# The last group's rows ahead of its shared expert in both routings, and six groups summed in the second expert stage

## The chip, the cores and the metric

The kernel runs on one core of a Trainium2 chip. Five engines work side by side, each on its own queue of instructions: TensorE (PE, with its weight loads PEld), VectorE (DVE), ScalarE (ACT), GpSimd (POOL) and SyncE (SP). SP, ACT and POOL also issue DMAs. The metric is the time of one execution on the device in microseconds (us); lower is better.

## The reference

The input is 16 x 256 tokens of width 256. It passes a feed-forward layer, an attention layer and the same feed-forward layer again, each behind a layer norm, with residual sums:

```python
x = x + 0.5 * ffn(layernorm(x))
x = x + attn(layernorm(x))
x = x + 0.5 * ffn(layernorm(x))

def ffn(x):                     # 64 experts of width 64, 4 per token, and a shared expert of width 512
    logits = flat @ router_w
    scores = softmax(logits)
    _, topk_idx = top_k(logits + router_bias, 4)
    comb = ...                  # the four scores, made to sum to 1
    g = silu(einsum('nd,edf->nef', flat, wg)); u = einsum('nd,edf->nef', flat, wu)
    routed = einsum('ne,nef,efd->nd', comb, g * u, wd)
    shared = (silu(x @ swg) * (x @ swu)) @ swd
    return routed + shared
```

## The kernel before

The 4096 tokens are 32 tiles of 128, taken as NG = 8 groups of GT = 4 tiles. `x_res` (X in the code) stays in SBUF throughout. There are six stages: routing with the shared expert (`route_and_shared`, layer 0), experts (layer 0), attention, `route_and_shared` (layer 1), `experts` (layer 1), and `combine_and_store`. The order of work on each engine is written out by hand; semaphores are the only link between the engines, and each stage ends with a barrier.

**A routing.** For each group g: VectorE normalises the tokens (`normalise`), TensorE transposes them (`flip_x`, line 545, into the banks `p_t`), ScalarE copies the transposes out (`keep_xnT`, line 484), TensorE computes the logits (`logits_of`, line 557), ScalarE copies them (`keep_logits`, line 488), and VectorE picks the four experts of each token (`choose`, lines 297 to 319; the mask is complete at line 318). Then slots are dealt out: TensorE counts (`count`, line 565), VectorE `open_tiles`, TensorE `base` (lines 572 and 573), VectorE `place_tiles`, TensorE `planes` (lines 578 to 585, into `p_t[0]` and `p_r`), and VectorE `take_rows` (lines 338 to 353), which frees the planes at line 341 and ends with the 16 columns of row numbers of the group, `st.rows`. GpSimd waits for them and scatters the group's 16 blocks of 128 rows to `sorted_x` in DRAM (line 253). `advance` updates the running counts.

**The shared expert** runs between these steps: per group four up-products on TensorE (`up(g, c)`, line 524), a SiLU each on ScalarE (line 492), a product each on VectorE (`gate(g, c)`, line 270), two down-products on TensorE (`down(g, h)`, line 534) and two sums into `x_res` on VectorE (`add_shared(g, h)`, line 275). `up(g, c)` waits for the gate two steps back, `down` for all four gates of its group and for the sum before.

In layer 0 (the first routing) all 8 groups run so, in one loop over g. Group g + 1 is transposed and its logits computed behind `up(g, 3)`, and `choose(g + 1)` opens the next turn. In layer 1 (the second routing) the rows of group g + 1 are prepared during the shared expert of group g, and the loop runs over `groups` = 7 groups: group 7 gets its rows there, but its shared expert is left to the last stage, for which its transposed tokens are kept in a buffer of their own, `late_xnT`. As the table of the expert weights `st.up` shares its memory with the transposed tokens, SP loads it in parts, each once the up-products that read the tokens there are done (line 227).

**An expert stage.** 192 slots of 128 tokens form 96 pairs. TensorE, ScalarE and VectorE work the pairs in a pipeline of four buffers each; the inputs come from `sorted_x`. In layer 1 GpSimd scatters the results of each pair to DRAM in two indirect DMAs (line 761), ordered by token. When the pairs that can hold a group's tokens are done, ScalarE's queue issues four reads of 0.5 MB into `yk[g % 2]` (`take_results`, line 865), VectorE adds them to `x_res` with the weights `comb` (`add_results`, line 944, 16 adds a group) and SP stores the group to `out` (`store_sums`, line 720). EARLY = 5 groups are summed so.

**The last stage** (`combine_and_store`): SP reads the results of groups 6 and 7 (line 988); TensorE computes the shared expert of group 7 (lines 1001 and 1008) with ScalarE (line 1057) and VectorE (lines 1027, 1032); VectorE adds the results of groups 5, 6 and 7 (line 1022) between its gates; ScalarE's queue stores the groups in halves (line 1053).

Of the kernel before, what the change touches and what calls it, by code (L numbers as in the profile page):

```python
# [13 lines left out]
P = 128  # L14
# [10 lines left out]
GT = 4  # L25
# [6 lines left out]
EARLY = 5  # L32
# [4 lines left out]
def ds(start, size):  # L37
    return bass.ds(start, size)
# [57 lines left out]
def route_and_shared(nc, mem, io, st, layer):  # L96
# [4 lines left out]
    groups = NG - late  # L101
    GE = GT * E
    with m.stack:
# [86 lines left out]
        keep = mem if late else m  # L190
        up_done = keep.sem(n + "up_done")
        silu_done = keep.sem(n + "silu_done")
        gated = keep.sem(n + "gated")
        down_done = keep.sem(n + "down_done")
        added = keep.sem(n + "added")
        st.late_counts = (up_done, silu_done, gated, down_done, added)
# [8 lines left out]
        def _(sp):  # L205
# [52 lines left out]
        def _(v):  # L258
# [152 lines left out]
            if first_layer:  # L411
# [5 lines left out]
                for g in range(NG):  # L417
                    choose(g)
# [3 lines left out]
                    if g + 1 < NG:  # L422
                        normalise(g + 1)
# [10 lines left out]
                    gate(g, 3)  # L434
                    advance(g)
            else:
# [6 lines left out]
                for g in range(groups):  # L443
# [10 lines left out]
                    choose(g + 1)  # L454
# [3 lines left out]
                    open_tiles(g + 1)  # L458
                    gate(g, 2)
                    place_tiles(g + 1)  # L460
                gate(groups - 1, 3)
                take_rows(NG - 1)
                advance(NG - 1)
                take_logits(NG - 1)
            shift_logits()
            add_shared(groups - 1, 0)
            owners()
            shares()
            add_shared(groups - 1, 1)

        @block.scalar
        def _(act):
# [3 lines left out]
            if late:  # L476
                late4 = st.late_xnT[:, :].rearrange("p (c h w) -> p c h w", c=KC, h=2)
            xnT4 = xnT.rearrange("p (g c h w) -> p g c h w", g=NG, c=KC, h=2)

            def keep_xnT(g, h):  # L480

                act.wait_ge(xnT_done, 2 * g + h + 1)
                to = late4[:, :, h, :] if late and g == NG - 1 else xnT4[:, g, :, h, :]
                nc.scalar.activation(to, p_t[h][:, :].rearrange("p (c w) -> p c w", c=KC), ACT.Copy).then_inc(xnT_copied, 1)
# [16 lines left out]
            for g in range(groups):  # L501
                silu(g, 0)
                if late:
# [1371 lines left out]
```

## Time and profile before

| | |
|---|---|
| median of 3 runs | 1477.63 us (1475.01 to 1477.64) |
| the profiled execution: its time, its span | 1471.32 us, 1469.5 us |
| busy share: TensorE, VectorE, ScalarE, GpSimd | 85%, 62%, 49%, 58% |
| mean granted TensorE clock | 0.95 of full speed |
| first routing | 0 to 252 us |
| first experts, attention, second routing | 252 to 1174 us |
| second experts | 1174 to 1440 us |
| last stage | 1440 to 1469.5 us |

The times of the stages are read from the first loads of each stage in the timeline. The profile is one execution; its busy shares are means over stages with different limits, so they say little on what a change in one stage is worth. A row of the timeline gives start, duration, engine, line, operation, tiles and count, and in brackets how long the engine had stood idle and what released it.

### The profile page before, as it was taken

The page shows a single profiled execution, that of the slowest core. Times are in us where ns is not written, and L with a number is a line of the kernel's source. Part 1 is how long each engine was busy: PE and PEld are TensorE (multiplying, and loading weights), DVE is VectorE, ACT ScalarE, POOL GpSimd, SP SyncE. Part 2 cuts the span into 40 slices and gives each one's busy share as a digit, 9 for nine tenths or more (in the row PEclk, how much of TensorE's full clock was granted, in tenths as well). Part 3 has the DMA queues.
Part 4 walks back from the last instruction along what each step waited for, and adds up shares of the span by engine and source line. Part 5 has one row for each costly group of instructions (what it writes and reads, how often), then busy time and mean ns, then how long its engine had stood idle before and what let it go on. Part 6 is the DMA issues. An engine that isn't in the chain of part 4 may idle for free. (4 is left out here: it accounts for less than half of the span.)

```text
span 1469.5 us, 27762 instructions
## 1 busy us (share of the span) xinstructions
PE 1248.0 (85%) x7917; PEld 811.4 (55%) x7971; DVE 906.4 (62%) x2890; ACT 712.9 (49%) x1370; POOL 856.9 (58%) x1056
## 2 busy tenths in 40 slices
PE   5999993999999258988988899689999399988876
PEld 2565652777777034555545455346566277666653
DVE  5777763222222479999999997368777434346646
ACT  1111110666666048988988888411111066556550
POOL 1476664444444776777777742136666557777761
PEclk9999997999999579999999999879999799999998
DMA  9993323899898311111111100033233378899985
GB/s 367 394 400 127 110 90 121 254 300 296 284 298 272 107 41 47 37 50 36 41 45 36 43 7 1 21 144 110 92 111 121 110 246 279 263 316 361 355 312 176
DMA packets 111701, 250.54 MB, mean 170 GB/s; under 512 B 23184, under 2 KB 56592, under 8 KB 110224
## 3 DMA queue, kind: packets, MB, share of 16 engines
q0 software_dynamic: 43008, 127.71, 25.3%
q1 hardware_dynamic: 61136, 106.47, 21.4%
q10 hardware_dynamic: 7488, 15.57, 3.2%
q8 instruction: 28, 0.46, 0.1%
q14 instruction: 41, 0.34, 0.1%
HBM read 134.58 MB, written 115.08 MB: 170 GB/s over the span
## 5 line engine op out<-in xcount | busy, mean ns | idle before, releaser
L253 POOL DMA_INDIRECT sorted_x<-r_xn,rows x256 | 257.7, 1007 | 188.3 <-DVE rows L353 102.4
L761 POOL DMA_INDIRECT results<-e_y,e_dest x192 | 187.0, 974 | 78.8 <-issue 46.0
L796 PE MATMUL e_p_u<-up,e_xT 128*128 x1536 | 209.0, 280 | 6.2 <-ACT e_hT L852 4.8
L796 PEld LDWEIGHTS e_p_u<-up,e_xT 128*128 128x128 f32 x1536 | 190.1, 195 | 11.6 <-issue 11.1
L1340 DVE TENSOR_REDUCE a_mx<-a_p_s 128x2 f32<-128x512 f32 x256 | 172.3, 682 | 14.7 <-PE a_p_s L1595 13.0
L788 PE MATMUL e_p_x<-ident,e_xt 128*128 128x128 f32 x768 | 128.9, 292 | 60.6 <-DMA e_xt<-sorted_x 58.1
L859 ACT ACTIVATE e_y<-e_p_y 128x512 f32<-128x512 f32 x192 | 114.7, 597 | 115.2 <-PE e_p_y L811 62.5
L492 ACT ACTIVATE r_hT<-r_p_g 128x512 f32<-128x512 f32 x60 | 35.8, 597 | 274.7 <-PE r_p_u L524 274.7
L1494 ACT ACTIVATE a_prob<-a_p_e 128x512 f32<-128x512 f32 x256 | 148.8, 606 | 8.7 <-PE a_p_e L1606 4.6
L788 PEld LDWEIGHTS e_p_x<-ident,e_xt 128*128 128x128 f32 x768 | 83.3, 144 | 125.8 <-DMA e_xt<-sorted_x 72.4
L841 ACT ACTIVATE e_xT<-e_p_x 128x512 f32<-128x512 f32 x192 | 114.4, 596 | 71.6 <-PE e_p_x L788 60.5
L1304 POOL DMA_INDIRECT a_yk<-results,rows x128 | 126.9, 992 | 36.7 <-issue 34.3
L811 PE MATMUL e_p_y<-e_dn,e_hT 64*128 64x256 f32 x768 | 136.3, 432 | 0.0
L902 DVE TENSOR_TENSOR e_h<-e_sg,e_p_u 128x128 f32<-128x128 f32 x192 | 54.4, 283 | 130.8 <-ACT e_sg L846 126.5
L909 DVE COPY e_hT<-e_p_u 128x128 f32<-128x128 f32 x96 | 28.0, 292 | 166.7 <-PE e_p_u L803 166.7
L524 PE MATMUL r_p_g<-up,sup 128*128 128x512 f32 x240 | 123.5, 638 | 0.0
L754 POOL DMA_DIRECT2D results<-e_y x96 | 52.3, 544 | 114.8 <-ACT e_y L859 114.8
L534 PE MATMUL r_p_d<-sdown,r_hT 128*128 128x256 f32 x480 | 110.7, 384 | 7.9 <-DVE x_res L275 4.5
L524 PE MATMUL r_p_u<-up,sup 128*128 128x512 f32 x240 | 113.5, 595 | 0.0
L1595 PE MATMUL a_p_s<-a_qkT 128*128 128x256 bf16 x512 | 99.3, 277 | 10.8 <-DVE a_mx L1340 10.3
L534 PEld LDWEIGHTS r_p_d<-sdown,r_hT 128*128 128x128 f32 x480 | 91.7, 193 | 30.2 <-issue 14.3
L1595 PEld LDWEIGHTS a_p_s<-a_qkT 128*128 128x128 bf16 x512 | 40.7, 98 | 96.0 <-DVE a_mx L1340 58.6
(209 smaller groups left out, 2316.6 us busy)
## 6 DMA issues: line engine op xcount, KB each, us to landing
sorted_x<-r_scratch SPq DMA_DIRECT2D x48, 528.0 KB, 16.5
e_xt<-sorted_x POOLq DMA_DIRECT2D x96, 264.0 KB, 4.3
e_xt<-sorted_x SPq DMA_DIRECT2D x96, 264.0 KB
e_dn<-in_dn SPq DMA_DIRECT2D x384, 64.0 KB, 3.3
results<-e_y POOLq DMA_DIRECT2D x96, 256.0 KB, 3.6
yk<-results ACTq DMA_DIRECT2D x24, 512.0 KB
up<-in_up SPq DMA_DIRECT2D x2, 4096.0 KB, 20.4
up<-in_up SPq DMA_DIRECT2D x8, 1024.0 KB, 5.1
```

The source lines that it names most:

```text
L253: pool.indirect_dma_start(io.sorted_x[:, :], bass.IndirectOffsetOnAxis(ap=st.rows[:, k, t:t + 1], axis=0), xn[:, t, :], None).then_inc(sca ...
L524: last = nc.tensor.matmul(dst[c % 2][:, :], st.sup[:, kc, w, c * P:(c + 1) * P], xnT[:, g * GW + kc * GT * P:g * GW + (kc + 1) * GT * P], ...
L534: last = nc.tensor.matmul(p_d[:, (j % 2) * D:(j % 2 + 1) * D], hT[g % 2][:, c, j * P:(j + 1) * P], st.sdown[:, c, :], start=(c == 0), stop ...
L761: pool.indirect_dma_start(io.results[:, :], bass.IndirectOffsetOnAxis(ap=dest[:, i:i + 1], axis=0), y[p % 4][:, j, :], None).then_inc(y_ou ...
L788: last = nc.tensor.transpose(p_x[b][:, j, c, :], xt[q][:, j, c * P:(c + 1) * P], st.ident[:, :])
L796: last = nc.tensor.matmul(p_u[b][:, j * P:(j + 1) * P], xT[b][:, j, c, :], st.up[:, ds(at[j] + c * 2 * F, 2 * F)], start=(c == 0), stop=(c ...
L811: last = nc.tensor.matmul(p_y[b][:, j, 0:D], hT[q][j * F:(j + 1) * F, :], dn[q][j * F:(j + 1) * F, :], start=True, stop=True)
L859: nc.scalar.activation(y[q][:, :, :], p_y[q % 2][:, :, 0:D], ACT.Copy).then_inc(y_ready, 1)
L1304: pool.indirect_dma_start(yk[TB * par + j][:, k, :], None, io.results[0:NX * P, :], bass.IndirectOffsetOnAxis(ap=st.rows[:, k, t:t + 1], a ...
L1340: nc.vector.tensor_reduce(mx[:, q, REP * u:REP * u + REP], p_s[k % 2][:, :].rearrange("p (r t) -> p r t", r=REP), AX.X, ALU.max).then_inc( ...
L1494: nc.scalar.activation(prob[k // TB][:, k % TB, :], p_e[k % 2][:, :], ACT.Exp, scale=float(HD) ** -0.5)\
L1595: last = nc.tensor.matmul(p_s[k % 2][:, r * S:(r + 1) * S], qkT[par][:, REP * u + r, q * P:(q + 1) * P], qkT[par][:, NH + u, :], start=Tru ...
```

## The change

In the first routing the loop now runs over the first seven groups. In its last turn (group 6) the fourth up-product, its SiLU and its gate are left out, so that the transposes, logits and choice of group 7 come at once. The rest of group 6 and all of group 7 is written out behind the loop: the steps that lead to group 7's rows are placed ahead of most of its shared expert, the down-products and sums of group 6 lie between them.

In the second routing the loop runs over all 8 groups. The shared expert of group 7 thus follows in its place, behind the rows of group 7, and nothing of it is left to the last stage: `late_xnT`, `groups` and the products in `combine_and_store` are gone. SP's last load of expert weights waits for all 32 up-products in place of 28.

EARLY is 6: the second expert stage also adds and stores group 5, and ScalarE's queue also issues the reads of group 6 there. The last stage reads group 7 and adds groups 6 and 7.

```diff
-EARLY = 5
+EARLY = 6
@@ route_and_shared, sync
             for g in range(1, NG, 2):
-                sp.wait_ge(up_done, min(g + 1, groups) * HC)
+                sp.wait_ge(up_done, (g + 1) * HC)
@@ vector, first layer
-                for g in range(NG):
-                    choose(g)
+                choose(0)
+                for g in range(NG - 1):
                     gate(g, 0)
                     if g:
                         add_shared(g - 1, 0)
-                    if g + 1 < NG:
-                        normalise(g + 1)
+                    normalise(g + 1)
...
                     gate(g, 2)
                     take_rows(g)
-                    gate(g, 3)
+                    if g < NG - 2:
+                        gate(g, 3)
                     advance(g)
+                    choose(g + 1)
+                g = NG - 1
+                gate(g - 1, 3)
+                gate(g, 0)
+                open_tiles(g)
+                take_logits(g)
+                gate(g, 1)
+                place_tiles(g)
+                add_shared(g - 1, 0)
+                take_rows(g)
+                add_shared(g - 1, 1)
+                advance(g)
+                gate(g, 2)
+                gate(g, 3)
@@ vector, second layer
-                for g in range(groups):
+                for g in range(NG):
...
-                gate(groups - 1, 3)
-                take_rows(NG - 1)
-                advance(NG - 1)
-                take_logits(NG - 1)
+                gate(NG - 1, 3)
             shift_logits()
-            add_shared(groups - 1, 0)
+            add_shared(NG - 1, 0)
             owners()
             shares()
-            add_shared(groups - 1, 1)
+            add_shared(NG - 1, 1)
@@ scalar
-            for g in range(groups):
+            for g in range(NG):
                 silu(g, 0)
-                if late:
+                if late and g + 1 < NG:
...
                 silu(g, 2)
-                silu(g, 3)
-                if first_layer and g + 1 < NG:
+                if first_layer and g < NG - 2:
+                    silu(g, 3)
+                if first_layer and g < NG - 1:
                     keep_xnT(g + 1, 0)
                     keep_xnT(g + 1, 1)
                     keep_logits(g + 1)
+                if late or g >= NG - 2:
+                    silu(g, 3)
@@ tensor, first layer
-                for g in range(NG):
+                for g in range(NG - 1):
...
                     planes(g)
-                    up(g, 3)
-                    if g + 1 < NG:
-                        flip_x(g + 1, 0)
-                        flip_x(g + 1, 1)
-                        logits_of(g + 1)
+                    if g < NG - 2:
+                        up(g, 3)
+                    flip_x(g + 1, 0)
+                    flip_x(g + 1, 1)
+                    logits_of(g + 1)
+                g = NG - 1
+                up(g - 1, 3)
+                up(g, 0)
+                count(g)
+                up(g, 1)
+                base(g)
+                down(g - 1, 0)
+                planes(g)
+                down(g - 1, 1)
+                up(g, 2)
+                up(g, 3)
@@ tensor, second layer: the loop over NG, its steps for group g + 1 behind "if g + 1 < NG"
-            down(groups - 1, 0)
+            down(NG - 1, 0)
             owners()
-            down(groups - 1, 1)
+            down(NG - 1, 1)
@@ experts, sync and scalar
+                store_sums(EARLY - 2)
                 store_sums(EARLY - 1)
...
-                    if g < NG - 2:
+                    if g < NG - 1:
                         take_results(g, j)
+                take_results(NG - 2, GT - 1)
@@ combine_and_store: all of @block.tensor, the gates, sums and SiLUs of group 7 removed
-            take(EARLY + 1)
-            take(late)
+            for h in range(2):
+                sp.wait_ge(summed, GT * K * (last - 2) + 2 * K * (h + 1))
                 for j in (2 * h, 2 * h + 1):
...
+            for g in (EARLY, last):
+                for h in range(2):
+                    add_results(g, h)
```

## Rows read from the trace of the kernel before

**Rows 1.** The chain that ended last, its shares of the span by line.

```profile
by line: PE c_p_g L1001 0.6%; DVE x_res L1022 0.5%; PE c_p_u L1001 0.5%; DVE x_res L1032 0.0%; DVE c_hT L1027 0.0%; ACT c_hT L1057 0.0%; DVEq L970 0.0%; issue 0.0%
```

**Rows 2.** Timeline of the last stage: start, duration, engine, line, count.

```profile
1439.83 11.29 SPq L988 DMA_DIRECT2D yk<-results  x8
...
1439.87 3.26 DVE L1022 SCALAR_TENSOR_TENSOR x_res<-yk,comb,x_res 128x256 f32<-128x256 f32 x8 [11.69 <-PEq L645]
...
1465.38 1.29 DVE L1032 SCALAR_TENSOR_TENSOR x_res<-c_p_d,x_res 128x512 f32<-128x512 f32 x2
```

**Rows 3.** Page, costliest groups: count, busy us, mean ns, idle before.

```profile
L761 POOL DMA_INDIRECT results<-e_y,e_dest x192 | 187.0, 974 | 78.8 <-issue 46.0
```

**Rows 4.** Timeline of the first routing's end, TensorE, VectorE and ScalarE.

```profile
194.50 1.98 PE L524 MATMUL r_p_g<-up,sup 128*128 128x512 f32 x4
...
196.39 0.42 DVE L341 TENSOR_TENSOR r_scratch<-r_scratch,r_p_t 128x256 f32<-128x256 f32 x1
...
198.04 1.04 PE L545 MATMUL r_p_t<-ident,r_xn 128*128 128x128 f32 x8
...
201.70 1.94 PE L524 MATMUL r_p_g<-up,sup 128*128 128x512 f32 x4
...
205.19 3.62 PE L534 MATMUL r_p_d<-sdown,r_hT 128*128 128x256 f32 x16
...
206.54 0.29 DVE L318 TENSOR_TENSOR r_scratch<-r_scratch 128x256 bf16<-128x256 bf16 x1
...
219.73 0.27 PE L578 MATMUL r_p_t<-r_scratch,after 128*128 128x256 bf16 x1
...
221.16 0.42 DVE L338 TENSOR_SCALAR r_scratch<-r_p_t 128x256 f32<-128x256 f32 x1
...
224.38 0.60 ACT L492 ACTIVATE r_hT<-r_p_g 128x512 f32<-128x512 f32 x1 [3.85 <-PE r_p_u L524]
...
226.28 0.17 DVE L353 TENSOR_TENSOR rows<-r_scratch 128x16 uint32<-128x16 uint32 x1
...
235.43 0.69 DVE L275 SCALAR_TENSOR_TENSOR x_res<-r_p_d,x_res 128x512 f32<-128x512 f32 x1 [1.16 <-PE r_p_d L534]
```

**Rows 5.** Timeline of the first routing's end, GpSimd.

```profile
220.06 0.96 POOL L253 DMA_INDIRECT sorted_x<-r_xn,rows  x1 [0.30 <-issue]
226.73 0.96 POOL L253 DMA_INDIRECT sorted_x<-r_xn,rows  x1 [5.71 <-DVE rows L353]
231.70 0.96 POOL L253 DMA_INDIRECT sorted_x<-r_xn,rows  x1 [4.02 <-issue]
...
249.35 0.96 POOL L253 DMA_INDIRECT sorted_x<-r_xn,rows  x1 [0.30 <-issue]
```

**Rows 6.** Timeline of the second expert stage, GpSimd, the 114th scatter.

```profile
1330.31 0.96 POOL L761 DMA_INDIRECT results<-e_y,e_dest  x1 [0.59 <-issue]
```

**Rows 7.** Timeline of the second routing's end and of the next stage's first load.

```profile
1141.98 0.27 PE L578 MATMUL r_p_t<-r_scratch,after 128*128 128x256 bf16 x1
...
1148.52 0.17 DVE L353 TENSOR_TENSOR rows<-r_scratch 128x16 uint32<-128x16 uint32 x1
...
1171.17 0.96 POOL L253 DMA_INDIRECT sorted_x<-r_xn,rows  x1 [0.30 <-issue]
1174.00 1.75 SPq L704 DMA_DIRECT2D e_xt<-sorted_x  x4
```

**Rows 8.** Stretches: busy us by engine (instructions), granted clock, DMA share, GB/s.

```profile
1100.00:1140.00 40.00, 39.99 (x164) 24.76 (x163) 29.18 (x95) 5.33 (x10) 28.11 (x28) 1.00 0.33 121
1150.00:1160.00 10.00, 5.64 (x17) 4.28 (x16) 6.82 (x16) 0.31 (x1) 5.17 (x7) 0.66 0.19 69
1420.00:1425.00 5.00, 3.10 (x25) 2.61 (x26) 0.93 (x6) 1.81 (x5) 2.94 (x4) 1.00 1.04 389
1425.00:1440.00 15.00, 4.98 (x34) 3.07 (x33) 1.34 (x8) 3.85 (x10) 9.59 (x10) 0.80 0.41 140
1440.00:1445.00 5.00, 5.00 (x7) 2.13 (x8) 3.13 (x8) 0.00 (x0) 0.00 (x0) 0.56 0.83 278
```

More of the change, by code:

```diff
@@ L100, in route_and_shared @@
     late = not first_layer
-    groups = NG - late
     GE = GT * E
@@ L189, in route_and_shared @@
         routed = m.sem(n + "routed")
[L190 to L196, printed above, removed]
+        up_done = m.sem(n + "up_done")
+        silu_done = m.sem(n + "silu_done")
+        gated = m.sem(n + "gated")
+        down_done = m.sem(n + "down_done")
+        added = m.sem(n + "added")
         last_group = (0, NG // 2 - 1, NG - 1)
@@ L482, in keep_xnT @@
                 act.wait_ge(xnT_done, 2 * g + h + 1)
-                to = late4[:, :, h, :] if late and g == NG - 1 else xnT4[:, g, :, h, :]
-                nc.scalar.activation(to, p_t[h][:, :].rearrange("p (c w) -> p c w", c=KC), ACT.Copy).then_inc(xnT_copied, 1)
+                nc.scalar.activation(xnT4[:, g, :, h, :], p_t[h][:, :].rearrange("p (c w) -> p c w", c=KC), ACT.Copy).then_inc(xnT_copied, 1)
             def keep_logits(g):
@@ L555, in logits_of @@
                         at = c * GT * P + j * P
-                        tokens = st.late_xnT[:, at:at + P] if late and g == NG - 1 else xnT[:, g * GW + at:g * GW + at + P]
-                        last = nc.tensor.matmul(p_lg[:, j * E:(j + 1) * E], tokens, st.rw[:, c, :],
+                        last = nc.tensor.matmul(p_lg[:, j * E:(j + 1) * E], xnT[:, g * GW + at:g * GW + at + P], st.rw[:, c, :],
                                                 start=(c == 0), stop=(c == KC - 1))
@@ L619, in _ @@
                 planes(0)
-                for g in range(groups):
+                for g in range(NG):
                     if g:
                         up(g, 0)
-                    flip_x(g + 1, 0)
-                    flip_x(g + 1, 1)
+                    if g + 1 < NG:
+                        flip_x(g + 1, 0)
+                        flip_x(g + 1, 1)
                     if g:
                         down(g - 1, 0)
-                    logits_of(g + 1)
+                    if g + 1 < NG:
+                        logits_of(g + 1)
                     up(g, 1)
@@ L630, in _ @@
                         down(g - 1, 1)
-                    count(g + 1)
+                    if g + 1 < NG:
+                        count(g + 1)
                     up(g, 2)
-                    base(g + 1)
+                    if g + 1 < NG:
+                        base(g + 1)
                     up(g, 3)
-                    planes(g + 1)
-            down(groups - 1, 0)
+                    if g + 1 < NG:
+                        planes(g + 1)
+            down(NG - 1, 0)
             owners()
-            down(groups - 1, 1)
+            down(NG - 1, 1)
 def experts(nc, mem, io, st, layer):
@@ L971, in combine_and_store @@
         X = st.x
-        late = NG - 1
-        hT = m.sb(n + "hT", [P, HC, GT * P])
-        p_g = [m.ps(n + f"p_g{i}", [P, 512]) for i in range(2)]
-        p_u = [m.ps(n + f"p_u{i}", [P, 512]) for i in range(2)]
-        p_d = [m.ps(n + f"p_d{i}", [P, 512]) for i in range(2)]
-        up_done, silu_done, gated, down_done, added = st.late_counts
+        last = NG - 1
         got, summed, stored = st.got, st.summed, st.stored
         block = m.stack.enter_context(nc.Block(no_gpsimd_drain=True))
-        assert late == EARLY + 2
+        assert last == EARLY + 1
@@ L995, in _ @@
-        @block.tensor
-        def _(pe):
-            for c in range(HC):
-                pe.wait_ge(gated, late * HC + c - 1)
-                for dst, w in ((p_g, 0), (p_u, 1)):
-                    for kc in range(KC):
-                        last = nc.tensor.matmul(dst[c % 2][:, :], st.sup[:, kc, w, c * P:(c + 1) * P],
-                                                st.late_xnT[:, kc * GT * P:(kc + 1) * GT * P], start=(kc == 0), stop=(kc == KC - 1))
-                last.then_inc(up_done, 1)
-            pe.wait_ge(gated, late * HC + HC)
@@ L1005, in _ @@
             for h in range(2):
+                sp.wait_ge(summed, GT * K * (last - 2) + 2 * K * (h + 1))
                 for j in (2 * h, 2 * h + 1):
-                    for c in range(HC):
-                        last = nc.tensor.matmul(p_d[h][:, (j % 2) * D:(j % 2 + 1) * D], hT[:, c, j * P:(j + 1) * P],
-                                                st.sdown[:, c, :], start=(c == 0), stop=(c == HC - 1))
-                last.then_inc(down_done, 1)
+                    sp.dma_start(st.yk[last % 2][:, j, :, :], io.token_results[last * GT + j, :, :]
+                                 .rearrange("p (k d) -> p k d", k=K)).then_inc(got[last % 2][h], 16)
@@ L1012, in _, with add_results @@
+            sp.wait_ge(stored, 16 * (EARLY + 2 * (NG - EARLY)))
         @block.vector
         def _(v):
-            def add_results(g, h, ks):
-                for k in ks:
+            def add_results(g, h):
+                for k in range(K):
                     if k == 0:
```

56 lines of the change are left out of this document (11 added, 45 removed).

## The prediction, made before the change was run

> **What bounds the kernel now.** I read the views backwards in time. The chain that ended last covers only the last 30 us, and in it TensorE holds 1.1% of the span and VectorE's adds 0.5% [rows 1]: the last stage is bound by the shared expert of group 7, which starts only there. Its first work stands at 1439.87, the last add ends at 1465.38 + 1.29 = 1466.67 [rows 2], and the span ends at 1469.5, so 2.8 us pass from that add to the landed store. One stage earlier, the second expert stage is bound by GpSimd: 192 scatters with a mean of 0.97 us [rows 3], each some 0.30 us behind the one before, so 1.27 us apart, or 244 us. Whatever neither delays those scatters nor the landing of the last is free there.
>
> The end of each routing is bound by GpSimd too. In the first, TensorE sets the pace of a group: group 6's last scatter ends at 220.06 + 0.96 = 221.02, and GpSimd then waits 5.71 us for the rows of group 7. Its 16 scatters, 1.26 us apart but for one pause, run from 226.73 to 250.3, while the other engines have finished at 236.1 [rows 4, 5]. So the first expert stage starts when group 7's rows allow, and TensorE has 14 us to spare. In the second routing group 7's rows come at 1148.7, the last scatter starts at 1171.17 and the next stage's first load at 1174.00, 2.8 us later [rows 7].
>
> A pause to keep apart: behind the first scatter of group 7 GpSimd stands idle 4.02 us with nothing that the profile names [rows 5]. It precedes the 114th indirect transfer of the routing. Among the scatters of the results the gap ahead of the 114th stands out too, at 0.59 us against 0.30 [rows 6]. It goes with the count, which the change leaves alone.
>
> **Part 1, the last stage.** Removed: 32 matmuls of 512 columns, 32 of 256, four SiLUs, four gates, two adds and the 16 adds of group 5. Left are groups 6 and 7, 32 adds on VectorE at 3.26 / 8 = 0.41 us [rows 2]: 13.0 us, from 1439.87 to 1452.9. With the same 2.8 us for the store the span ends at 1455.7 instead of 1469.5: **-13.8 us**. The condition is that the operands are there. Group 6's reads now leave ScalarE's queue behind the last pairs of the expert stage, so they land before the stage starts or soon after. Group 7's 2.1 MB start at 1439.83 as the first reads do now [rows 2]; those moved 1.4 MB by 1445, at 278 GB/s over that stretch, start-up included [rows 8]. So half (1.05 MB) is in by about 1444 and all by about 1447; VectorE wants them at 1446.4 and 1449.7. Cover 2 to 3 us; without it each late us costs one. I bound the term by -11 and -14.
>
> **Part 2, the first routing.** TensorE's order up to the planes of group 6 is unchanged, and so are group 6's rows. Then the transposes of group 7 come before the fourth up-product of group 6. They need the bank that VectorE's L341 frees at 196.39 + 0.42 = 196.8, and the up-product at 194.50 used to cover that wait, so TensorE stands some 2.4 us; that costs nothing by itself, as TensorE has the 14 us. The new queue in order: transposes and logits 201.70 - 198.04 = 3.7, to 200.5; one up-product is 198.04 - 194.50 = 3.54, so the fourth of group 6 and the first of group 7 reach 207.6; count 0.2; second up 211.4; base 0.2; the down-product of group 6 takes 3.6, to 215.2; the planes are done in 1.0, at 216.2 (planes from 219.73, VectorE on them at 221.16 behind a gate) [rows 4]. take_rows takes 226.28 + 0.17 - 221.16 = 5.3: rows at 221.5 instead of 226.45.
>
> The other queues. VectorE: the mask of group 7 now ends at 206.54 + 0.29 [rows 4], behind a gate that moves away and behind logits that come 1.2 us earlier; so the count finds it before 207.6. The gates of group 6 and 7 that now stand ahead of open_tiles and place_tiles wait for SiLUs of products already in that queue. What VectorE has before take_rows (add_shared of group 6, waiting for the down-product) ends about 216.0. ScalarE's copies of the transposes now go ahead of one SiLU and release TensorE. SP's last load of expert weights waits for the last up-product, now near 227, and has 20 us. GpSimd is free of group 6 at 221.02 + 0.30, so rows at 221.5 leave it almost no gap: **-5.0 us** on everything behind. It can't beat -5.4 through the rows; if VectorE's and TensorE's waits add up worse, -2.5. If the pause shrinks to the 0.59 us that it has where GpSimd comes to it without an idle time, 3.4 more [rows 5, 6]. I keep the pause at the length that it has at this place.
>
> **Part 3, the second routing.** Here the rows of group 7 already stood ahead, and their instant (1148.7) doesn't move. What is added lies beside the 22 us of scatters: four up- and two more down-products, on TensorE from the planes at 1141.98 on. From the planes of group 7 in the first routing (219.73) to the last add (235.43 + 0.69) it is 16.4 us, of which 1.4 was a gate queued behind take_rows (SiLU done at 224.38 + 0.60, take_rows at 226.28 + 0.17) [rows 4]; that holds one up-product and two down-products. Three more up-products (10.6) and two more down-products (7.2): 1141.98 + 16.4 - 1.4 + 17.8 = 1174.8. The scatters have landed at about 1173.7 (next stage at 1174.00 less 0.3 for the change of stage). So the cover is 1.1 us too short: **+1.1 us**, between 0 and +3. SP's last load of weights now waits for the last up-product, near 1164, in place of 1142: 1 MB at the 389 GB/s of a saturated stretch [rows 8] is 2.7 us, landed before 1170. TensorE then comes to the experts after a shorter idle time, perhaps at the higher clock; I don't count that gain, and the bound of 0 stands for it.
>
> **Part 4, the second expert stage.** VectorE gains the 16 adds of group 5 (6.5 us) in its last eight steps; it is busy 1.34 of the 15 us from 1425 to 1440 [rows 8]. ScalarE issues four more reads of 0.5 MB behind pairs 92 to 95; behind them stand the last copies of results, which GpSimd needs at 1430 and later, and by then these waited for nothing but buffers. SP's two stores come behind all its loads. Price on GpSimd: its mean scatter is 974 ns [rows 3], an undisturbed one 0.96 us, so 192 x 14 ns = 2.7 us are lost now, beside 80 such adds if all of it is theirs; 16 more cost at most **+0.5 us**. The Trainium skill (GPSIMD Engine Reference, section 8, Key points) has a rule that speaks against this move: GpSimd shares its SBUF interfaces with VectorE and contends with VectorE instructions that have two SBUF inputs, as these adds do. By that rule the 14 ns are the adds' and the term stands; were they due to anything else, it would be 0.
>
> **The sum.** -13.8 - 5.0 + 1.1 + 0.5 = -17.2. Against its own execution: span 1469.5 to 1452.3, its time 1471.3 to 1454.1. That execution lies 6.3 us under the median of the runs, 1477.63; carried to the median the forecast is 1460.4, say **1460 us**.
>
> **The rivals.**
> (A) The first routing gives nothing: the new order makes a wait that I missed on a queue ahead of take_rows, and the change does less than its words say. For it: TensorE's new 2.4 us stall and five waits chained across three engines. Against it: 5 us of slack would all have to go. Time: 1460.4 + 5.0 = 1465.
> (B) The pause shrinks with GpSimd's idle time: 1460.4 - 3.4 = 1457. For it: 0.59 us in a stage that came to it busy [rows 6]; against it: one sample, and a stage with other transfers.
> (C) The reads of group 6 and the store of group 5 find no room. They are 2.1 + 0.5 MB, at 389 GB/s 6.7 us; the DMA engines are full at 1420 to 1425, but at 0.41 from 1425 to 1440, which leaves 8.8 us [rows 8]. If none of that room were usable, the last scatter's landing would slip by the whole: 1467. The Trainium skill (DMA: Bandwidth & Descriptors, "Issuing engines are not separate DMA queues") says that transfers from different queues run on the same 16 engines, so that moving a read from SP's queue to ScalarE's buys no bandwidth. By that rule only the earlier instant helps, which the row of 0.41 allows.
> (D) Slower: TensorE at its lower level (1.2 GHz) through group 7 of the second routing. At 1150 to 1160 the granted clock is 0.66, in a stretch with TensorE busy 5.64 of 10 us [rows 8]; the 28.5 us of products from the planes to the end would then take twice as long, the stage would end 29.6 us late, and -13.8 - 5.0 + 0.5 + 29.6 = +11.3: 1489. It turns the sign once about 18 us are lost so, some two thirds of the products at the lower level. Against it: with work queued the clock was 1.00 through 1100 to 1140 [rows 8], and here the queue is unbroken from the planes to 1164.
>
> **How the numbers follow.** Forecast 0.66, A 0.12, B 0.10, C 0.09, D 0.03. The unknown terms run from -14 - 8.4 + 0 + 0 = -22.4 (1455) to -11 - 2.5 + 3 + 2 = -8.5 (1469), hardly both ends at once; A, B and C lie inside, and the runs of before spread by 2.6. Range 1454 to 1468. A measurement of this kernel can tell about 0.2%, 3 us, from no change: faster 0.96, within 0.01, slower 0.03.
>
> **What would show it.** Right: GpSimd goes from group 6's scatters to group 7's in the first routing with a gap under 1 us; TensorE idles some 2.4 us before the transposes of group 7; in the second routing the last add, not the last scatter, ends the stage; the chain at the end is 32 adds and a store, about 16 us. Wrong: a wait on group 7's reads in the last stage, a late mask or late planes in the first routing, GpSimd waiting for results after 1425, or a granted clock below 1 with matmuls queued in the second routing.

## The result, and the profile after

| | before | after |
|---|---|---|
| median of 4 runs | 1476.79 us (1475.01 to 1477.64) | 1459.82 us (1455.09 to 1460.21) |
| the profiled execution: its time, its span | 1471.32 us, 1469.5 us | 1460.21 us, 1458.4 us |
| mean granted TensorE clock | 0.950 | 0.951 |

The ratio is 0.9879, with a 95% interval of [0.9856, 0.9902]: the medians differ by 17.0 us, and the interval is 14 to 21 us. The forecast of 1460 us was for the median, and the total met it. The stages tell another story than the total, so the profile after is read stage by stage, in the order of the prediction's parts.

**The last stage.** The chain that ended last, by line and in its three pieces; it answers to [rows 1]:

```profile
by line: DVE x_res L1024 0.8%; DVEq L998 0.0%; issue 0.0%
3 pieces in order of time: start us, us, what
1442.95 0.04 issue
1442.99 12.36 DVE x_res L1024 x31
1455.35 0.40 DVEq L998
```

TensorE has left the chain. The timeline of the same stage (start, duration, engine, line, operation, tiles, count, idle before) answers to [rows 2]:

```profile
1438.49 0.96 POOL L788 DMA_INDIRECT results<-e_y,e_dest  x1 [0.30 <-issue]
1442.95 1.76 SPq L1010 DMA_DIRECT2D yk<-results  x4
1442.99 12.76 DVE L1024 SCALAR_TENSOR_TENSOR x_res<-yk,comb,x_res 128x256 f32<-128x256 f32 x32 [11.16 <-PEq L671]
1446.28 9.88 ACTq L1037 DMA_DIRECT2D out<-x_res  x4
```

The 32 adds run 12.76 us without a gap, so the reads of group 7 were always in time. The stage takes 1458.4 - 1442.95 = 15.45 us where it took 29.67. But its first read stands 4.46 us behind the start of the last scatter; before it was 1439.83 - 1436.97 = 2.86, from [rows 2] and the last scatter in the trace of before:

```profile
1436.97 0.96 POOL L761 DMA_INDIRECT results<-e_y,e_dest  x1 [0.30 <-DMA results<-e_y,e_dest]
```

**The first routing.** TensorE and VectorE at its end, answering to [rows 4]:

```profile
193.98 0.27 PE L595 MATMUL r_p_r<-unit_p,r_scratch 64*128 64x256 bf16 x1
196.63 1.70 PE L556 MATMUL r_p_t<-ident,r_xn 128*128 128x128 f32 x8 [2.38 <-DVE r_scratch L338]
199.01 3.67 PE L567 MATMUL r_p_r<-rw,up 128*128 128x64 f32 x16 [0.69 <-ACT up L492]
202.48 3.73 PE L535 MATMUL r_p_g<-up,sup 128*128 128x512 f32 x4
...
219.37 0.27 PE L588 MATMUL r_p_t<-r_scratch,after 128*128 128x256 bf16 x1
...
225.50 0.17 DVE L350 TENSOR_TENSOR rows<-r_scratch 128x16 uint32<-128x16 uint32 x1
```

The forecast 2.4 us stall is there, at 2.38 us. What stands behind it was not forecast: the same transposes that took 1.04 us take 1.70, and half an up-product (the row of four, x4) that took 1.94 us takes 3.73. The windows show the clock beside it. Columns: the stretch; its length; busy us (count) of PE, PEld, DVE, ACT, POOL; the granted clock; DMA share; GB/s. First the kernel before, then the one after:

```profile
194.50:198.00 3.50, 3.50 (x9) 1.58 (x9) 3.36 (x6) 0.00 (x0) 0.41 (x1) 1.00 0.12 45
198.00:202.00 4.00, 3.21 (x26) 2.88 (x25) 3.71 (x17) 1.67 (x4) 1.11 (x2) 1.00 0.00 0
202.00:206.00 4.00, 4.00 (x12) 2.06 (x11) 3.74 (x20) 0.89 (x2) 3.09 (x4) 1.00 0.30 106
```

```profile
190.00:196.00 6.00, 4.25 (x16) 1.85 (x15) 2.78 (x7) 0.60 (x1) 3.67 (x4) 1.00 0.31 113
196.00:200.00 4.00, 2.68 (x13) 2.31 (x13) 3.76 (x12) 1.19 (x2) 0.00 (x0) 0.61 0.00 0
200.00:204.00 4.00, 4.00 (x15) 3.26 (x15) 2.00 (x13) 0.38 (x1) 2.88 (x3) 0.50 0.20 70
204.00:208.00 4.00, 4.00 (x7) 1.68 (x6) 3.56 (x19) 0.00 (x0) 3.03 (x4) 0.61 0.29 104
208.00:212.00 4.00, 4.00 (x14) 1.57 (x12) 0.69 (x1) 0.67 (x2) 3.08 (x4) 1.00 0.28 101
```

Before, TensorE works on through this place at a clock of 1.00. After, it stands 2.38 us and then runs at 0.50, its level of 1.2 GHz, from about 197 to 207 (0.61, 0.50 and 0.61 in the three windows). GpSimd's timeline, answering to [rows 5], shows what that costs:

```profile
219.81 0.96 POOL L250 DMA_INDIRECT sorted_x<-r_xn,rows  x1 [0.30 <-issue]
225.96 0.96 POOL L250 DMA_INDIRECT sorted_x<-r_xn,rows  x1 [5.19 <-DVE rows L350]
230.22 0.97 POOL L250 DMA_INDIRECT sorted_x<-r_xn,rows  x1 [3.30 <-issue]
...
247.98 0.96 POOL L250 DMA_INDIRECT sorted_x<-r_xn,rows  x1 [0.30 <-issue]
251.28 2.24 POOL L777 DMA_DIRECT2D e_xt<-sorted_x  x4 [2.35 <-POOLq L102]
```

The wait for the rows of group 7 is 5.19 us, hardly less than the 5.71 of before. The first load of the first experts stands at 251.28; in the trace of before it is at 252.65. So 1.4 us came of the 5.0 forecast in this trace, 0.7 of it from a shorter pause (3.30 against 4.02).

**The second routing**, answering to [rows 7]:

```profile
1169.41 0.96 POOL L250 DMA_INDIRECT sorted_x<-r_xn,rows  x1 [0.30 <-issue]
1171.79 0.69 DVE L272 SCALAR_TENSOR_TENSOR x_res<-r_p_d,x_res 128x512 f32<-128x512 f32 x1 [1.08 <-PE r_p_d L545]
1172.83 1.75 SPq L730 DMA_DIRECT2D e_xt<-sorted_x  x4
```

The last add ends at 1172.48 and the load follows 0.35 us later; from the last scatter to the load it is 3.42 us, before 2.83. The windows of this stage and of the end of the second experts answer to [rows 8]:

```profile
1150.00:1160.00 10.00, 10.00 (x33) 5.94 (x32) 3.99 (x5) 1.20 (x2) 6.43 (x7) 1.00 0.22 81
1160.00:1173.00 13.00, 9.65 (x38) 6.58 (x36) 5.22 (x15) 2.19 (x3) 7.94 (x9) 1.00 0.50 174
1425.00:1440.00 15.00, 6.10 (x43) 3.90 (x39) 4.73 (x18) 4.75 (x11) 9.82 (x10) 0.84 0.83 282
```

The added products of group 7 keep TensorE at 1.00. From 1425 to 1440 the DMA engines are busy 0.83 of the time, where it was 0.41.

### The profile page after: what moved, and what is told of

The parts are those of the page before. It is cut to its first block and busy times, and to the rows that moved or that the text cites. A ratio compares the mean times of both kernels' runs of the same rounds, so it can differ in the third digit from the quotient of the medians.

```text
span 1458.4 us, 27826 instructions
## 1 busy us (share of the span) xinstructions
PE 1252.3 (86%) x7970; PEld 812.0 (56%) x7971; DVE 907.1 (62%) x2890; ACT 711.4 (49%) x1370; POOL 855.2 (59%) x1056
## 5 line engine op out<-in xcount | busy, mean ns | idle before, releaser
L535 PE MATMUL r_p_g<-up,sup 128*128 128x512 f32 x256 | 132.1, 640 | 0.0
L535 PE MATMUL r_p_u<-up,sup 128*128 128x512 f32 x256 | 121.3, 596 | 0.0
L545 PE MATMUL r_p_d<-sdown,r_hT 128*128 128x256 f32 x512 | 116.3, 380 | 4.2 <-DVE r_hT L267 2.8
L545 PEld LDWEIGHTS r_p_d<-sdown,r_hT 128*128 128x128 f32 x512 | 96.4, 190 | 27.5 <-issue 11.5
L1581 PE MATMUL a_p_e<-a_qkT 128*128 128x512 bf16 x256 | 97.8, 383 | 12.1 <-ACT a_prob L1469 10.0
```

Source lines behind the costliest of these rows:

```text
L535: last = nc.tensor.matmul(dst[c % 2][:, :], st.sup[:, kc, w, c * P:(c + 1) * P], xnT[:, g * GW + kc * GT * P:g * GW + (kc + 1) * GT * P], ...
L545: last = nc.tensor.matmul(p_d[:, (j % 2) * D:(j % 2 + 1) * D], hT[g % 2][:, c, j * P:(j + 1) * P], st.sdown[:, c, :], start=(c == 0), stop ...
```

## The experiments

Theory: the stall ahead of the transposes lowers TensorE's clock, and that takes the gain of Part 2; the reads of group 6 delay the last scatter. Rivals: the new order itself is too slow (a chain of waits, rival A of the prediction); the adds or the store of group 5 delay the second experts. Runs e1 to e4 shared one chip and its runs of the kernel before (median 1473.71 us), e5 to e8 another (1475.41), e9 and e10 a third (1475.90).

**The change again, and the same with the stall filled.** e1 and e9 are the changed kernel, unaltered. In e2 and e10 TensorE computes three matmuls of 512 columns ahead of the transposes of group 7, into a bank that is overwritten afterwards: products that nothing uses. They only keep TensorE at work. (Each such matmul stands in the trace as two, so the three are a row of x6.)

```diff
+            def fill(g):
+                pe.wait_ge(gated, g * HC + 2)
+                for i in range(3):
+                    nc.tensor.matmul(p_g[1][:, :], st.sup[:, i % KC, 0, 3 * P:4 * P],
...
                     if g < NG - 2:
                         up(g, 3)
+                    else:
+                        fill(g)
```

> The changed kernel once more, unedited, for a second profile of the lengths of its stages. If the lengths of the stages belong to the order of the work, the first expert stage's first load stands again at 251.3 us, the second expert stage lasts 270 us (first load to the first read of the last stage) and the last stage 15.4 us. If the second expert stage varies by itself from run to run, it lies anywhere between 265 and 271 us here, while the other stages repeat within 0.5 us.

> The changed kernel with three extra up-products of 512 columns (2.6 us at the full clock, results never used) in the place where TensorE stands still for 2.4 us before the transposes of group 7 in the first routing. Order and waits are otherwise the same. Theory that the stall lets the granted clock fall: transposes in 1.0 us instead of 1.7, logits in 2.0 instead of 3.7, the next up-product in 3.5 instead of 5.8; rows of group 7 at about 221.3 instead of 225.6, first load of the experts near 247, the whole 4.3 us faster than the changed kernel. Rival, that the chain of waits over three engines is late whatever the clock: rows again at 225 or later, the time unchanged.

Measured: e1 1456.65 us, ratio 0.9863 [0.982, 0.9906]; e2 1456.99 us, 0.988 [0.9843, 0.9917]. In the trace of e1 the stall is again 2.38 us, and the first load stands at 249.88. The clock falls again, but for a shorter time:

```profile
196.00:200.00 4.00, 2.48 (x15) 2.27 (x15) 3.76 (x10) 1.08 (x2) 0.00 (x0) 0.74 0.00 0
200.00:204.00 4.00, 4.00 (x14) 2.97 (x14) 2.53 (x17) 0.38 (x1) 2.98 (x3) 0.50 0.20 70
204.00:208.00 4.00, 4.00 (x10) 1.76 (x9) 3.44 (x16) 0.60 (x1) 2.95 (x4) 0.90 0.29 104
```

If the clock is either 1.00 or 0.50, these three means make 6.9 us at 0.50, and the three of the first trace (0.61, 0.50, 0.61) make 10.2. Five traces have this first routing unaltered (after, e1, e5, e6, e9), all with the stall of 2.38 us. In e1 and e5, with some 7 us at 0.50, GpSimd waits 3.92 and 3.95 us for the rows of group 7; in after, e6 and e9, with some 10 us, 5.19 to 5.20.

TensorE in e2:

```profile
194.69 2.84 PE L543 MATMUL r_p_g<-up,sup 128*128 128x512 f32 x6
197.37 1.04 PE L563 MATMUL r_p_t<-ident,r_xn 128*128 128x128 f32 x8
199.14 2.00 PE L574 MATMUL r_p_r<-rw,up 128*128 128x64 f32 x16 [0.74 <-ACT up L492]
200.98 1.94 PE L535 MATMUL r_p_g<-up,sup 128*128 128x512 f32 x4
```

Its windows of the same stretches as above:

```profile
196.00:200.00 4.00, 3.26 (x20) 2.18 (x18) 3.79 (x9) 1.09 (x2) 0.00 (x0) 1.00 0.00 1
200.00:204.00 4.00, 4.00 (x18) 2.36 (x17) 3.73 (x26) 0.38 (x1) 2.62 (x3) 1.00 0.20 70
```

And its GpSimd:

```profile
222.13 0.96 POOL L250 DMA_INDIRECT sorted_x<-r_xn,rows  x1 [0.42 <-DVE rows L350]
226.38 0.97 POOL L250 DMA_INDIRECT sorted_x<-r_xn,rows  x1 [3.29 <-issue]
...
247.41 1.71 POOL L786 DMA_DIRECT2D e_xt<-sorted_x  x3 [2.33 <-POOLq L102]
```

The transposes start 0.7 us later than in the change and everything behind them is earlier: the clock stays at 1.00, the rows come with a gap of 0.42 us (under 1 us, as forecast), and the first load stands at 247.41, that is 5.2 us ahead of the kernel before. Part 2's 5.0 us are there once TensorE has work in the stall; this shows that the stall and the clock behind it took them. In the time of the whole kernel the 4.3 us that were expected of it don't show (e2 against e1). Both kernels once more, on another chip:

> The changed kernel again, with more timed runs, as the yardstick for the next run. If the clock falls in the gap of the first routing in every execution, first load 49.5 to 51 us after group 6's first scatter once more; ratio to the kernel before 0.986 to 0.989.

> The kernel with the filler in TensorE's gap, with more timed runs. First load 46.6 us after group 6's first scatter, 2.8 to 4.4 us earlier than with the changed kernel. If that reaches the end of the program, its time is 3 to 4 us under the changed kernel of the same chip, ratio to the kernel before 0.984 to 0.986; if the later stages give it back, the two times are the same.

Measured: e9 1458.08 us, 0.9878 [0.9847, 0.9909]; e10 1454.94 us, 0.9856 [0.9825, 0.9887]. The traces repeat (gap 0.42 us in e10, first loads at 250.87 and 247.27); e10 has the lowest median of all runs, but the intervals overlap. The gain at the first load is shown, one in the total is not.

**The stall moved.** e3 puts the fourth up-product of group 6 and its SiLU back ahead of the transposes; the rest of the new order stays.

```diff
-                if first_layer and g < NG - 2:
+                if first_layer and g < NG - 1:
                     silu(g, 3)
...
-                    if g < NG - 2:
-                        up(g, 3)
+                    up(g, 3)
...
-                up(g - 1, 3)
                 up(g, 0)
```

> The changed kernel with the fourth up-product of group 6 (and its SiLU) put back ahead of the transposes of group 7, the rest of the new order kept. Theory of the clock: no stall and no fall; transposes near 197.7 and logits done near 201.4 as before the change, rows of group 7 near 219, so that GpSimd goes straight on from group 6 near 220.8 and the first load stands near 246.3: 5 us faster than the changed kernel. Rival, that the chain of waits is late whatever the clock: rows at 222 or later, 3 us faster at most.

Measured: 1456.18 us, 0.9875 [0.9839, 0.991]; first load at 248.69, gap 1.68 us. The stall ahead of the transposes is gone, and two shorter ones follow at the count, in TensorE's timeline:

```profile
203.59 1.88 PE L535 MATMUL r_p_u<-up,sup 128*128 128x512 f32 x4
207.06 0.29 PE L575 MATMUL r_p_r<-ones_b,r_scratch 128*64 128x1 bf16 x4 [1.59 <-DVE r_scratch L315]
207.74 2.88 PE L535 MATMUL r_p_g<-up,sup 128*128 128x512 f32 x4 [0.39 <-DVE r_hT L267]
```

And in its windows:

```profile
204.00:208.00 4.00, 2.02 (x9) 0.85 (x8) 3.86 (x15) 0.60 (x1) 3.07 (x4) 1.00 0.28 101
208.00:212.00 4.00, 4.00 (x6) 1.55 (x6) 3.05 (x7) 0.00 (x0) 3.10 (x3) 0.59 0.28 101
```

The clock falls here too, behind 1.59 us of idle time and 0.39 more, to 0.59 over the next 4 us. The expectation had missed that the count would wait. So the loss goes with the stall, not with the transposes.

**No stall at all.** e7 reorders the whole end of the first routing so that TensorE always has useful work: up(6, 3) ahead of the transposes as in e3, and the first down-product of group 6 between up(7, 0) and the count; VectorE's gates and sums follow in the same order.

```diff
...
                 up(g, 0)
+                down(g - 1, 0)
                 count(g)
                 up(g, 1)
                 base(g)
-                down(g - 1, 0)
                 planes(g)
...
```

> The changed kernel with the first routing reordered so that TensorE meets no wait: the fourth up-product of group 6 back ahead of the transposes of group 7, its gate ahead of the choice of group 7, the first down-product of group 6 ahead of the count, the planes straight behind the base, the second gate of group 7 behind take_rows. Theory of the clock: granted clock 1.00 through 194 to 220, rows of group 7 before GpSimd is done with group 6, first scatter of group 7 20.3 us after that of group 6 (26.1 before, 24.2 and 25.7 with the change, 21.4 with the filler), first load 45.6 us after it. Time 3 to 5 us under the changed kernel, ratio to the kernel before about 0.985. Rival, that rows this early only meet the pause or a busier GpSimd: first load no earlier than with the filler, 46.6 us.

Measured: 1459.3 us, 0.9872 [0.9844, 0.99]. The clock is 1.00 from 194 to 212. GpSimd goes straight from group 6 to group 7, but its pause is longer than in the filled kernel, 3.70 against 3.29 us, and the first load stands at 247.75:

```profile
220.74 0.96 POOL L250 DMA_INDIRECT sorted_x<-r_xn,rows  x1 [0.30 <-issue]
222.01 0.96 POOL L250 DMA_INDIRECT sorted_x<-r_xn,rows  x1 [0.30 <-issue]
226.68 0.97 POOL L250 DMA_INDIRECT sorted_x<-r_xn,rows  x1 [3.70 <-issue]
```

No earlier than with the filler: with a gap of 0.42 us the filled kernel was already at the limit that GpSimd sets. The 3 to 5 us that were expected in the whole time against the changed kernel don't show here either (0.9872, where the change had 0.9863 to 0.9879).

**The first routing of before.** e4 takes back Part 2 alone: loop over all 8 groups, choice at the turn's start, up(g, 3) ahead of the next group's transposes.

```diff
-                for g in range(NG - 1):
+                for g in range(NG):
+                    choose(g)
...
-                    choose(g + 1)
-                g = NG - 1
-                gate(g - 1, 3)
...
```

> The changed kernel with the first routing as it was before, the rest of the change kept. If the first routing brought what the profile shows, this is 0.4 to 1.4 us slower than the changed kernel (rows of group 7 at 226.1 instead of 225.6); if it brought the 5 us forecast and the profile was an odd one, 5 us slower. The ratio to the kernel before is then about 0.989.

Measured: 1463.26 us, 0.9925 [0.9903, 0.9948]; first load at 253.56, gap 5.70 us, pause 4.25 us. That is 11 us faster than before, and 6 to 7 us slower than e1 to e3 on the same chip (1456.18 to 1456.99). Its first load is 6.2 us later than in e2, 4.9 later than in e3 and 3.7 later than in e1, and its time is 6.3, 7.1 and 6.6 us longer. So against e2 the difference at the first load is found again in the total; against e1, the change itself, the total differs by 2.9 us more, which the intervals of the two ratios allow.

**Taking the second expert stage apart.** e6 moves the reads of group 6 back to the last stage and keeps the adds and the store of group 5 where the change put them; its edit stands here. e5 moves all three back (EARLY = 5).

```diff
-                    if g < NG - 1:
+                    if g < NG - 2:
                         take_results(g, j)
-                take_results(NG - 2, GT - 1)
...
-            for h in range(2):
-                sp.wait_ge(summed, GT * K * (last - 2) + 2 * K * (h + 1))
...
+            for g in (EARLY, last):
+                for h in range(2):
+                    sp.wait_ge(summed, GT * K * (g - 2) + 2 * K * (h + 1))
...
```

> The changed kernel with five groups summed in the second expert stage as before: the reads of group 6 and the adds of group 5 go back to the last stage, the shared expert of group 7 stays in the second routing. From the last scatter to the first read of the last stage: 2.9 us if the reads of group 6 are what delays the landing (it was 2.9 before and 4.1 to 4.9 with the change), 4 us or more if it is something else. From the first scatter of results to the last: 250 to 254 us, as with the change, if the added adds and reads cost GpSimd nothing; 250 or less if they cost it. Last stage 48 adds and a store, 22 us instead of 15.4. The whole 5 us slower than the changed kernel.

> The changed kernel with only the reads of group 6 moved back to SP's queue in the last stage; group 5 is still added in the expert stage. Landing of the last scatter in 2.9 us if the reads delay it. The last stage then waits for its first operands, about 4 us, and does 32 adds and a store: 19.9 us instead of 15.4. Sum: 3 us slower than the changed kernel. If the reads are not what delays the landing, 4.5 us slower.

> The kernel before, unedited, for a second profile of the lengths of its stages. From the first scatter of results to the last it was 250.4 us in the first profile; if this length varies by itself, it lies anywhere between 249 and 255 us here. The end of the second routing (last scatter to first load 2.8 us), the landing of the last scatter (2.9 us) and the last stage (29.7 us) repeat within 0.3 us, if they belong to the order of the work. Ratio to itself 1.000.

Measured: e5 1462.82 us, 0.991 [0.9876, 0.9943]; e6 1464.33 us, 0.9923 [0.9895, 0.9951]; e8, the kernel before, 1476.28 us, 1.0008 [0.9987, 1.0029]. The end of e6 in the timeline:

```profile
1434.99 0.96 POOL L788 DMA_INDIRECT results<-e_y,e_dest  x1 [0.30 <-DMA results<-e_y,e_dest]
1437.85 3.76 SPq L1010 DMA_DIRECT2D yk<-results  x8
1442.77 12.76 DVE L1024 SCALAR_TENSOR_TENSOR x_res<-yk,comb,x_res 128x256 f32<-128x256 f32 x32 [14.44 <-DMA yk<-results]
```

From the last scatter to the first read it is 2.86 us in e6, 2.86 in e5 and 2.87 in e8, as before. In the eight traces with the early reads it is 4.06 to 5.65 us (after, e1 to e4, e7, e9, e10), 4.66 in the mean. So the reads delay the last scatter's landing by 1.8 us, and the adds and the store don't. The packets say the same: the last of GpSimd's queue ends 2.04 us behind the start of that scatter in the four traces without the early reads and 3.2 to 4.8 us behind it in the eight with them, and the first read follows 0.8 to 0.9 us later in all twelve. Moved back, the reads cost more than they save: the adds of e6 start 4.92 us behind the first read, and its last stage is 20.35 us long. e6 was expected 3 us above the change; its ratio is 0.0044 to 0.006 above those of after, e1 and e9, 6.5 to 9 us, with intervals that overlap a little. In e5 the same stage takes 21.83 us, 48 adds in place of 32. So about 8 of Part 1's 14 us come from the shared expert and 6.4 from the adds and early reads.

**All stages together.** Instants and lengths in us, from the first loads and reads in the timelines:

| trace | first load of the first experts | from there to the first load of the second experts | from there to the last stage's first read | last stage | span |
|---|---|---|---|---|---|
| before | 252.65 | 921.35 | 265.83 | 29.67 | 1469.5 |
| e8 (before) | 252.50 | 920.81 | 267.47 | 30.42 | 1471.2 |
| after | 251.28 | 921.55 | 270.12 | 15.45 | 1458.4 |
| e1 (after) | 249.88 | 925.32 | 266.20 | 15.50 | 1456.9 |
| e9 (after) | 250.87 | 925.90 | 272.46 | 15.47 | 1464.7 |
| e4, old first routing | 253.56 | 926.28 | 266.49 | 15.47 | 1461.8 |
| e2, filled | 247.41 | 924.92 | 267.44 | 15.43 | 1455.2 |
| e10, filled | 247.27 | 924.81 | 269.50 | 15.42 | 1457.0 |
| e3, stall moved | 248.69 | 922.43 | 271.07 | 15.41 | 1457.6 |
| e7, no stall | 247.75 | 924.53 | 269.53 | 15.49 | 1457.3 |
| e5, five groups | 250.40 | 920.93 | 265.34 | 21.83 | 1458.5 |
| e6, late reads | 251.10 | 921.75 | 265.00 | 20.35 | 1458.2 |

The first and the last column of stages repeat within 1.4 us for the same code. The third column, from the first load of the first experts to that of the second, runs the same code in all ten rows below e8 and takes 920.9 to 926.3 us. A gain of 3 us ahead of it can't be followed through it in single executions.

Cut at the first matmuls of the attention and of the second routing, the third column has three parts. The first experts take 248.0 to 250.6 us and the attention 451.5 to 455.0, in no order that follows the changes. The second routing takes 220.3 us in both traces of before and 220.7 to 220.9 in seven of the change's, but 222.9 to 223.0 in e1, e9 and e10. There the clock fell once more near the start of that stage: 0.83 in e1 from 982.25 to 992.25, 30 to 40 us behind its first matmul, where the same stretch of after (981.99 to 991.99) has 1.00. All ten run the same code there, so this belongs to the execution and not to an experiment.

## Why the prediction was right and where it was wrong

**Part 1 held.** Forecast -13.8; the last stage is 14.2 us shorter in the profile pair. The adds take 0.40 us each (12.76 / 32), 0.41 forecast, and follow each other without a gap, so group 7's reads came in time. The cover was thinner than the 2 to 3 us of the forecast: where a trace has the landing of the last read of a half (after, e7; e1, e2, e3), the first add that needs it starts 0.9 to 1.8 us later.

**Part 2 failed, at one step.** The step is "TensorE stands some 2.4 us; that costs nothing by itself, as TensorE has the 14 us". The stall came to 2.38 us, at the instant forecast (transposes at 196.63, forecast 196.8). But it lowered the granted clock to 0.50, and the products behind it are on the path to the rows of group 7, not in the 14 us of spare time behind them. The logits end at 202.68 where 200.5 was forecast, the planes of group 7 start at 219.37 (forecast 215.2), the rows end at 225.67 (forecast 221.5). Late planes were among the prediction's own signs of being wrong, and the gap under 1 us among its signs of being right. With the clock held (e2) the gap is 0.42 us and the first load is 5.2 us earlier, so the order of the queues and the other terms of Part 2 were right. In the change the first load is 252.6 - 250.7 = 1.9 us earlier (means of the traces of before and e8, and of after, e1 and e9; with e5 and e6 the second mean is the same): 1.0 of it by earlier rows (25.15 us from group 6's first scatter to group 7's, before 26.14) and 0.8 by the shorter pause. Rival A had the result (little from the first routing) without this cause; rival D had the cause (1.2 GHz behind an idle time) but placed it in the second routing, where the clock stayed at 1.00. The Trainium skill (TensorE: Matmul & The Clock Gate, Part 1, What's actually happening) says that the slow level is the resting state and that activity releases it; the trace agrees, as 2.84 us of useless matmuls in the stall kept 1.00.

**Rival B, the pause.** It did shorten, from 4.02 to 4.25 us (before, e8, e4) to 3.30, but not with GpSimd's idle time ahead of it: gaps of 0.42, 1.68 and 5.19 us all gave 3.29 or 3.30, and no gap at all (e7) 3.70. The second routing has the same pause ahead of its own 114th scatter, 3.30 or 3.31 us in all twelve traces, the two of before among them (1153.48 in the trace of before). So 3.3 us is what it takes nearly everywhere, and the 3.70 and the 4.02 to 4.25 are the exceptions. The gap ahead of the 114th scatter of the results, on which the prediction built the rival, lies between 0.30 and 0.88 us over the twelve and is hardly the same thing. What sets its length stays open.

**Part 3 held, a little smaller.** Forecast +1.1; from the last scatter to the load it is 3.42 in place of 2.83, so +0.6, and the last add ends the stage, as forecast. The length of the whole stage says the same, +0.4 to +0.6 in the seven traces without the second fall of the clock. Part of it comes back behind: from the load to the first scatter of results it is 12.14 us where it was 12.53, though 11.6 to 13.4 over the other traces of the change's second routing.

**Part 4 was mis-sized.** Forecast +0.5 for slower scatters beside the adds, and nothing for the reads of group 6. The row of the scatters, answering to [rows 3]:

```profile
L788 POOL DMA_INDIRECT results<-e_y,e_dest x192 | 187.1, 974 | 82.0 <-issue 46.4
```

Against 187.0 us, it is +0.1. The premise of the forecast, that the time above 0.96 us goes with the adds, holds by their overlap: in the trace of after the 40 scatters that ran beside an add for more than 0.1 us took 1.03 us in the mean, the 145 that met none 0.96; before it was 33 with 1.05 and 152 with 0.96. What failed is the count: 16 more adds met only 7 more scatters, and stretched each a little less. The Trainium skill (GPSIMD Engine Reference, section 8, Key points) has GpSimd contend with VectorE instructions that read two operands from SBUF. The trace agrees for these adds, 1.03 against 0.96 us. The reads cost what the prediction set at nothing: 1.8 us at the landing, rival C in part. The whole stage, from the first load to the last stage's first read, is 269.1 us in the mean of eight traces with the early reads and 265.9 in the four without (e5, e6, before, e8), so 3.2 us; the 1.4 us beyond the landing lie inside the spread of the rows. The Trainium skill (DMA: Bandwidth & Descriptors, "Issuing engines are not separate DMA queues") has transfers of all queues share the same 16 engines; the trace agrees, with a DMA share of 0.83 and a late landing of a scatter from another queue.

**Why the total met the forecast all the same.** By the mean rows of the table the parts are -1.9 (Part 2), +0.6 (Part 3), +3.2 (Part 4) and -14.6 (Part 1, against the mean of before and e8): -12.7, where -17.2 was forecast. The medians differ by -17.0 us here (interval -14 to -21), and by -17.1 and -17.8 in e1 and e9. The step that carried the sum to the median took both kernels' profiled executions to lie equally far under their medians. They don't: those of before lie 3.3 to 5.5 us under (1473.03 and 1471.32, against 1476.28 and 1476.79), those of the change 0.4 to 8.4 us over (after, e1, e9). So about 4 us of the measured gain stand in no row. That figure rests on two profiled executions of before and three of the change, and executions of one kernel on one chip lie up to 14 us apart (1466.54 to 1480.63 for the kernel before, 1449.68 to 1458.66 in e1), so it need not have a cause. With two parts off by 3 us each the same way, it is luck as far as these rows tell that the total came out at the forecast.

Where a cause could lie, the record says only in part. Without Part 2 (e4) the rows give 0.6 + 3.2 - 14.6 = -10.8, and measured are -11 us [-8, -14], so nothing is missing there; that points to the new first routing, by one trace and an interval of 6 us. The third column points the other way: it is 921.1 us in the two rows of before and 923.8 in the mean of the ten others, of which 0.6 is Part 3's and 0.7 the second fall of the clock in three of the ten. That the other executions of the change kept the clock in the first routing is not shown, and all five that were profiled lost it. It stays open.

## What to carry to other kernels

A stall on an engine with time to spare is not free if what stands behind it is still on the path: look at the granted clock behind the nearest stall of that kind, and move work into the gap rather than out of it. When reads are pulled ahead into a stage that another engine's last transfers end, price their delay of that landing, and weigh it against what they save later (here 1.8 us at the landing, perhaps 3 over the stage, against 4.9). And follow a gain to the next stage's first load in several executions, since the total can agree with a forecast whose parts don't.

## What the runs showed of the hardware that was not expected

An idle time of 2.38 us in TensorE, behind work at 1.00, was followed by some 7 or 10 us at 0.50 in all five traces that have it; in e1 the transposes still took 1.06 us and the fall came with the logits. The transposes and a second wait of 0.69 to 0.74 us stand right behind it; as that wait is in e2 too, at a clock of 1.00, it did not do it alone. Idle times of 1.59 and 0.39 us in e3 were followed by 0.59. The pause of GpSimd ahead of the 114th scatter of the first routing took 3.29 to 4.25 us over the traces, and it is the same 3.30 us for idle times of 0.42 to 5.20 us ahead of it; in the second routing it took 3.30 or 3.31 us in every trace.
